# One contraction behind each unit of an attention table, and a quarter's remainders in two portions

## What was changed

From unit 5 on each unit is followed by one contraction, m = n - 5, and by the transposes of the contraction before it. The last contraction of a quarter (m % 4 == 3) is split: its first half comes right behind contraction m - 1, its second half in its own place. A new semaphore, `lower_done`, counts these first halves, and a G2 half that holds a quarter's first two units is freed by it instead of by `o_ps`. Contraction 11's second half and 12 to 15 stand behind the last unit.

The pieces of quarters 0 to 2 are made in four parts: quarter 0, quarter 1, the first 16 batches of quarter 2, and the other 48 of it. A part takes four units' places from unit 10 on (two remainders, two low parts); the low parts of quarter 1 and the third part come behind unit 15. The fourth part comes behind VectorE's first cut, with ScalarE's share before and behind its first `take_h`, and with the low parts behind `variance(0)`; `gather(2)` waits for it. The last set of table rows (m = 15) is written for 8 batches first, and for the other 56 behind the cut. GpSimd sets GG to zero after its first cut instead of before.

```diff
+BEHIND = 5
+FIRST = 16
+PARTS = ((0, 0, NB), (1, 0, NB), (2, 0, FIRST), (2, FIRST, NB))
...
             if half >= G2_RING and n % 2 == 0:
-                eng.wait_ge(o_ps, 4 * ((half - G2_RING) // 2 + 1))
+                if half % 2 == 0:
+                    eng.wait_ge(lower_done, (half - G2_RING) // 2 + 1)
+                else:
+                    eng.wait_ge(o_ps, 4 * ((half - G2_RING) // 2 + 1))
...
-        def contraction_after(n):
-            fg, r = divmod(n, UPF)
-            if fg == 0 or r < 2:
-                return ()
-            m = 4 * (fg - 1) + 2 * (r - 2)
-            return (m, m + 1)
+        def part_at(n):
+            return divmod(n - 2 * BEHIND, 4) if n >= 2 * BEHIND else (0, 4)
+        def part_of_table(ap, p, k):
+            q, b0, b1 = PARTS[p]
+            return ap[:, k, b0:b1, q * FB:(q + 1) * FB]
...
             pool.wait_ge(o_ps, NF * 4)
-            pool.wait_ge(h_tab, NF * 4 * VK)
-            for i in range(RING):
-                pool.memset(GG[i][:], 0.0).then_inc(gg_zero, 1)
+            pool.wait_ge(h_tab, NF * 4 * VK + VK)
...
+            cut(1)
+            pool.wait_ge(cut_pool, 3)
+            for i in range(RING):
+                pool.memset(GG[i][:], 0.0).then_inc(gg_zero, 1)
             pool.wait_ge(gg_zero, RING)
-            cut(1)
             normalise(0)
...
-                if n % UPF in (1, 2) and n > 2 * UPF:
-                    middle(n // UPF - 2, n % UPF - 1)
-                for m in contraction_after(n):
-                    o_evac(m)
+                if n >= BEHIND:
+                    o_evac(n - BEHIND)
+                p, r = part_at(n)
+                if r < 2:
+                    middle(p, r)
+            o_evac(4 * (NF - 1) - 1)
             for k in range(VK):
-                middle(NF - 2, k)
+                middle(2, k)
...
+            middle(3, 0)
             take_h(0)
+            middle(3, 1)
             squares(0)
...
-                if n % UPF == 0 and n >= 2 * UPF:
-                    turn(n - UPF - 1)
-                for m in contraction_after(n):
-                    contract(m, range(VK))
-                    if m % 4:
-                        turn(m - 1)
-            turn(4 * (NF - 1) - 1)
-            for m in range(4 * (NF - 1), 4 * NF):
+                if n >= BEHIND:
+                    m = n - BEHIND
+                    contract(m, range(VK) if m % 4 < 3 else (1,))
+                    if m % 4 == 2:
+                        contract(m + 1, (0,))
+                if n > BEHIND:
+                    turn(n - BEHIND - 1)
+            m = 4 * (NF - 1)
+            contract(m - 1, (1,))
+            turn(m - 2)
+            contract(m, (0,))
+            turn(m - 1)
+            for m in range(4 * (NF - 1) + 1, 4 * NF):
                 contract(m, (0,))
...
+                if i * TB == FIRST:
+                    pe.wait_ge(lo_ok, VK * len(PARTS))
...
-                if n % UPF == 0 and n >= 2 * UPF:
-                    table_rows(n - UPF - 1)
-                if n >= 2 * UPF:
-                    if n % UPF < 2:
-                        remainder(n // UPF - 2, n % UPF)
-                    else:
-                        low(n // UPF - 2, n % UPF - 2)
-                for m in contraction_after(n):
-                    if m % 4:
-                        table_rows(m - 1)
+                p, r = part_at(n)
+                if r < 2:
+                    remainder(p, r)
+                elif r < 4:
+                    low(p, r - 2)
+                if n > BEHIND:
+                    table_rows(n - BEHIND - 1)
...
+            for k in range(VK):
+                low(1, k)
+            table_rows(4 * (NF - 1) - 2)
             table_rows(4 * (NF - 1) - 1)
             for k in range(VK):
-                remainder(NF - 2, k)
+                remainder(2, k)
             one_hot_ids(0)
             one_hot_ids(1)
             for k in range(VK):
-                low(NF - 2, k)
-            for m in range(4 * (NF - 1), 4 * NF):
+                low(2, k)
+            for m in range(4 * (NF - 1), 4 * NF - 1):
                 table_rows(m)
+            table_rows(4 * NF - 1, 0, TB)
...
             cut()
             dve.wait_ge(sel_dve, 2)
+            table_rows(4 * NF - 1, TB, NB)
+            for k in range(VK):
+                remainder(3, k)
             centre(0)
             variance(0)
+            for k in range(VK):
+                low(3, k)
             normalise(0)
```

More of the change, by code:

```diff
@@ L202, in build @@
         gg_ld = [sem(f"gg_ld{i}") for i in range(RING)]
+        lower_done = sem("lower_done")
         gg_zero, gp_hi, gp_ready = sem("gg_zero"), sem("gp_hi"), sem("gp_ready")
@@ L457, in o_evac, with middle @@
                 act.activation(O1[m % 2][:], PS[:, o_bank(m), :], ACT.Relu).then_inc(o_sb, 1)
-            def middle(q, k):
-                act.wait_ge(rem_ok, VK * q + k + 1)
-                act.activation(Hmid[:, k, :, q * FB:(q + 1) * FB], rem[:, k], ACT.Copy).then_inc(mid_ok, 1)
+            def middle(p, k):
+                b0, b1 = PARTS[p][1:]
+                act.wait_ge(rem_ok, VK * p + k + 1)
+                act.activation(part_of_table(Hmid[:], p, k), rem[:, k, b0:b1], ACT.Copy).then_inc(mid_ok, 1)
             for n in range(UNITS):
@@ L675, in contract @@
                         ins.then_inc(o_ps, 1)
+                    elif j == 3:
+                        ins.then_inc(lower_done, 1)
             def turn(m):
@@ L918, in counts_out, with table_rows @@
                                     PS[32 * u:32 * u + NC, 5, :].rearrange("a (b n) -> a n b", n=NC)).then_inc(cnt_sb, 1)
-            def table_rows(m):
+            def table_rows(m, b0=0, b1=NB):
                 fg, j = divmod(m, 4)
@@ L927, in table_rows @@
                     src = PS[:, B_OT + m % 2, :].rearrange("p (f k u b) -> p k u f b", k=VK, u=2, b=NB)[:, k]
-                    dve.tensor_tensor(o, src, e.unsqueeze(3).broadcast_to([P, 2, 2, NB]), ALU.add).then_inc(h_tab, 1)
+                    dve.tensor_tensor(o[:, :, :, b0:b1], src[:, :, :, b0:b1],
+                                      e.unsqueeze(3).broadcast_to([P, 2, 2, b1 - b0]), ALU.add).then_inc(h_tab, 1)
             def mixture_weights(n):
@@ L948, in mixture_weights, with remainder @@
                                                  op0=ALU.mult, op1=ALU.add).then_inc(bias_dve, 1)
-            def remainder(q, k):
-                f = slice(q * FB, (q + 1) * FB)
+            def remainder(p, k):
+                q, b0, b1 = PARTS[p]
                 dve.wait_ge(h_tab, VK * 4 * (q + 1))
@@ L955, in remainder, with low @@
                     dve.wait_ge(lo_ok, VK * (q - 1) + k + 1)
-                dve.tensor_tensor(rem[:, k], Htab[:, k, :, f], upper(Htab[:])[:, k, :, f], ALU.subtract)\
-                   .then_inc(rem_ok, 1)
-            def low(q, k):
-                f = slice(q * FB, (q + 1) * FB)
-                dve.wait_ge(mid_ok, VK * q + k + 1)
-                dve.tensor_tensor(Hlo[:, k, :, f], rem[:, k], Hmid[:, k, :, f], ALU.subtract).then_inc(lo_ok, 1)
+                dve.tensor_tensor(rem[:, k, b0:b1], part_of_table(Htab[:], p, k), part_of_table(upper(Htab[:]), p, k),
+                                  ALU.subtract).then_inc(rem_ok, 1)
+            def low(p, k):
+                b0, b1 = PARTS[p][1:]
+                dve.wait_ge(mid_ok, VK * p + k + 1)
+                dve.tensor_tensor(part_of_table(Hlo[:], p, k), rem[:, k, b0:b1], part_of_table(Hmid[:], p, k),
+                                  ALU.subtract).then_inc(lo_ok, 1)
             bd(0)
```

## What the kernel has to compute

```python
h = weight.T[x]                                  # (64, 128, 64)
h = h + attention(layernorm(h))                  # over the sequence, 8 heads, sigmoid, relu at the end
h = h + mixture_of_experts(layernorm(h))         # 6 experts, the 2 best, three layers each

# attention
attn = sigmoid(einsum('bifh,bjfh->bijh', q, k) * SCALE)
wv   = einsum('bijh,bjfh->bifh', attn, v)
out  = relu(wv.reshape(b * s, f * h) @ Wo)
```

## Where the time went without the edit

| | |
|---|---|
| Time, median of 3 runs | 254.02 us (253.98 to 254.03) |
| Profiled execution, its own time | 255.31 us |
| Span from its first to its last instruction | 253.5 us |
| TensorE busy | 207.6 us (82%) |
| VectorE busy | 161.9 us (64%) |
| ScalarE busy | 104.2 us (41%) |
| GpSimd busy | 79.3 us (31%) |
| Mean granted clock of TensorE | 0.936 |

### Profiler output for the unedited kernel

The page is one execution under the profiler, slowest core; times in us unless marked ns, Lnnn a source line. Parts: engine busy times, 40 slices in busy tenths (PEclk is TensorE's granted clock), DMA queues, the critical chain, the costliest instruction groups (busy, mean ns, idle before and its releaser), DMA issues.

```text
span 253.5 us, 5895 instructions
## 1 busy us (share of the span) xinstructions
PE 207.6 (82%) x2356; PEld 88.8 (35%) x2356; DVE 161.9 (64%) x331; ACT 104.2 (41%) x188; POOL 79.3 (31%) x122
## 2 busy tenths in 40 slices
PE   0677875799799899976257799999899979999882
PEld 0354541234334434336056342525134323222220
DVE  4332852235967777993678688787969684754261
ACT  1238432133543453421253545465373645534430
POOL 4000563333453363005654180624414050101010
PEclk9999999579979999997856799999999999999998
DMA  7550499999999598230012857492909375576611
GB/s 158 126 151 20 127 221 219 243 239 244 233 257 228 142 286 255 76 83 3 6 35 78 219 145 182 124 222 80 222 24 233 79 191 114 133 178 178 144 31 41
DMA packets 26282, 37.85 MB, mean 149 GB/s; under 512 B 15888, under 2 KB 17104, under 8 KB 26256
## 3 DMA queue, kind: packets, MB, share of 16 engines
q1 hardware_dynamic: 19376, 19.92, 32.7%
q0 software_dynamic: 5216, 16.98, 26.3%
q10 hardware_dynamic: 1664, 0.58, 1.1%
HBM read 17.79 MB, written 2.83 MB: 81 GB/s over the span
## 4 chain that ended last, share of the span: by engine, by line
PE 53%; DVE 20%; ACT 8%; DMA 7%; issue 6%; POOL 5%; SPq 0%; DVEq 0%; ACTq 0%
PE PS L671 10%; PE PS L647 9%; PE PS L810 7%; PE PS L781 6%; DMA G<-Gs 5%; PE PS L797 5%; ACT H L485 4%; POOL st L391 4%; DVE lead L1066 3%; DVE Htab L928 2%; PE PS L683 2%; PE PS L723 2%; PE PS L821 2%; DVE nrm L1035 2%; DVE st L1029 2%
## 5 line engine op out<-in xcount | busy, mean ns | idle before, releaser
L228 POOL DMA_DIRECT2D G<-Gs x64 | 33.4, 529 | 61.0 <-ACT Gs L469 55.5
L647 PE MATMUL PS<-A,BD 32*32 32x256 f32 x1024 | 35.7, 404 | 9.4 <-ACT Gs L469 7.3
L1045 DVE SCALAR_TENSOR_TENSOR H2g<-PS,nb_s,WB 128x1024 f32<-128x1024 f32 x24 | 30.8, 1282 | 12.2 <-PE PS L797 12.1
L485 ACT ACTIVATE H<-PS,b_s 128x512 f32<-128x512 f32 x48 | 30.3, 681 | 17.4 <-PE PS L781 17.3
L972 DVE COPY Gs<-PS 128x512 f32<-128x512 f32 x32 | 20.9, 686 | 20.9 <-PE PS L647 11.5
L671 PE MATMUL PS<-G,cnt 128*64 128x512 f32 x128 | 32.7, 645 | 0.0
L469 ACT ACTIVATE Gs<-PS 128x512 f32<-128x512 f32 x32 | 17.6, 595 | 32.9 <-PE PS L647 28.9
L797 PE MATMUL PS<-H,W2s 64*64 64x512 f32 x192 | 26.1, 614 | 4.2 <-ACT H L485 4.2
L781 PE MATMUL PS<-X,W1s 64*128 64x512 f32 x96 | 28.0, 662 | 0.7 <-ACT H L485 0.7
L810 PE MATMUL PS<-H2g,W3s 128*64 128x512 f32 x96 | 25.4, 615 | 0.4 <-DVE H2g L1045 0.4
L647 PEld LDWEIGHTS PS<-A,BD 32*32 32x32 f32 x1024 | 16.2, 106 | 25.7 <-issue 11.1
(11 more groups left out here) (112 smaller groups left out, 300.2 us busy)
## 6 DMA issues: line engine op xcount, KB each, us to landing
G<-Gs POOLq DMA_DIRECT2D x64, 256.0 KB, 6.7
WB<-gate_scratch SPq DMA_DIRECT2D x48, 256.0 KB, 5.0
xb<-ids_scratch SPq DMA_DIRECT2D x8, 256.0 KB, 3.6
h_out<-Y SPq DMA_DIRECT2D x8, 256.0 KB, 3.9
GG<-gate_scratch SPq DMA_DIRECT2D x64, 12.0 KB
vo_scratch<-VOs SPq DMA_DIRECT2D x2, 256.0 KB, 2.1
VOr<-vo_scratch SPq DMA_DIRECT2D x4, 128.0 KB, 3.0
wk_s<-wk SPq DMA_DIRECT2D x2, 128.0 KB, 4.5
```

What stands on the lines that cost most here:

```text
L228: eng.dma_start(G2[half % G2_RING][first::8, :, :], Gs[n % GS_RING][:, m, :]).then_inc(sent[n % GS_RING][m], 16)
L485: ins = act.activation(H1[q][:, u * HT:(u + 1) * HT], PS[:, B_L1 + u, :], ACT.Relu, bias=b1_s[:, u, q:q + 1])
L647: ins = pe.matmul(PS[32 * x:32 * x + 32, B_G + i, w * NV:(w + 1) * NV], BD[n % BD_RING][rows, x].rearrange("p c f -> p (c f)")[:, w::2], A ...
L1045: dve.scalar_tensor_tensor(out=H2g[q][:], in0=two_banks(l2_bank(q)), scalar=nb2_s[:, q:q + 1], in1=WB[s % RING][:, q, :], op0=ALU.max, op1 ...
```

## A guess before measuring

TensorE, with units waiting for bank copies, was taken to pace the table stage. The first gather coming 5.4 us earlier, less 0.2 for sharing, took 5.2 off the 254.02 us median: 248.8 us, range 246.4 to 252.0.

## On the chip

Change in run time: -1.2%.

The changed kernel takes 250.90 us (median of four runs, 250.08 to 252.21) against 254.03 (253.98 to 254.41): ratio 0.988, 95% interval 0.983 to 0.992. That is 3.1 us less; 248.8 was forecast, 5.2 less. The sign is right, the size is not. The profiled execution took 250.74 us.

What follows compares the result with a forecast made beforehand.

Steps and rivals of the forecast that it cites:

- The interleaving: Table stage: a contraction behind every unit hides the bank copies, so unit 15 ends 4.6 us earlier, at 92.2.
- VectorE sets the pace: Rival, late units: sharing costs VectorE 0.5 us a unit, 3.0 less 1.1 of slack; 250.7 us, chance 0.08.
- the change doesn't do what it says: Rival, table stage: units still wait for bank copies and the 8.2 us stay; 253.5 to 254.0 us, chance 0.04.
- About 0.5 to 0.9 us of slack: Table stage: units 11 and 15 land that long before the contractions reading them, at 3.94 us a unit.
- the transfers set the pace: Rival, table stage: at 4.3 us a unit, unit 15 lands 2.7 us late for TensorE; 251.5 us, chance 0.10.
- the queue is not empty: Table stage start: unit 6 goes out near 58 us, but unit 5 lands only at 61.2, so transfers continue.
- the slow stretch at the start: Table stage start: TensorE waits for unit 3 and its clock stays at 1.2 GHz, costing 2.1 us.
- The tail: Unit 15 to first gather: TensorE's order sets the end, 17.5 us, putting the gather at 109.7, 5.4 earlier.
- All this costs nothing: Behind the first gather: postponed remainders, low parts, rows and cast fit into idle time, before any sharing charge.
- the charge of 0.2: Behind the first gather: 0.2 us for postponed remainders sharing SBUF access with GpSimd's first cut.
- The rival made from it: Rival, behind the first gather: shared access strictly in turn costs 0.7 us, not 0.2; 249.3 us, chance 0.04.
- I take the same off the median: Final sum: the 5.2 us lost from the profiled span also comes off the 254.02 us median, giving 248.8.

Runs made afterwards that it cites:

- contraction 0 later: Changed kernel with contraction 0 moved from behind unit 5 to behind unit 6; 251.75 us, and 250.19 us in a second run.
- Interleaving only: Changed kernel with the new contraction order, but third quarter and last table rows whole and GG zeroed first, as before the change; 251.05 us.
- before again: The kernel before the change, unedited, run and profiled a second time; 253.16 us.
- Low parts later: Changed kernel with the two postponed low parts moved behind the second centring and the second variance; 249.90 us.
- both later: Changed kernel with contraction 0 behind unit 6 and the postponed low parts in later VectorE gaps; 248.37 us, and 248.19 us again.

## Review

### Why the prediction was right in sign and 2 us too low

**The interleaving: right in kind.** TensorE paced the stage, units waited for copies, and one contraction behind each unit hides them. The price list was right: a unit 1.43, no unit late behind VectorE. "VectorE sets the pace" and "the change doesn't do what it says" are out. Over all profiles the table stage is 68.6 in the old order (three profiles) and 65.1 in the new (five, without the edit to contraction 0): 3.5 less.

**"About 0.5 to 0.9 us of slack" of the transfers: the first mis-sized term.** The slack is negative. In four of five profiles of the new order the second half of a quarter's first contraction waits, by 0.89, 0.78, 1.20 and 1.44 us; in the fifth only the second half of contraction 12 does (0.64). The step had misread a row: to unit 11's last issue (80.8) it added 3.3 us, the least of its four transfers, and this is the first one's. The last one takes longer, in the profile before:

```profile
L228 POOL DMA_DIRECT2D G<-Gs x1: 527/527/527, 80.8 to 80.8; - x1
...
DMA to landing us min/median/max: 4.6/4.6/4.6
```

So unit 11 landed by 85.4 and not 84.1, the pace was (85.4 - 52.6)/8 = 4.10 a unit and not 3.94, and by the step's own sum unit 15 lands at 102.5 (52.6 + 12 x 4.10 = 101.8, and 0.7 for late issues), 1.0 behind its reader at 101.5. The pace from unit 4 to 11 is 4.10 to 4.22 us in the three profiles of the old order and 4.05 to 4.30 in the five of the new one. In the old order no contraction came so early that it waited for them. The rival "the transfers set the pace" (4.3 us a unit) is thus in part true of the changed kernel.

The step also said that, unit 5 landing at 61.2, "the queue is not empty" when unit 6 goes out. But with unit 6 held back there is less in the queue: unit 5, issued at 44.1 to 47.9, lands within 10.2 to 12.0 us in the profile after, by about 58, and the windows show the queue low at 55 to 57. The forecast had taken the mean pace and not followed the queue through its start. This gap alone doesn't explain the waits, since with it closed ("contraction 0 later") TensorE waited again; how much of them is the gap's is open. Together with the slow stretch at the start (5.0 us, 2.5 lost, where 2.1 was taken) this makes 40.68 out of the forecast's 39.5: 0.89 + 0.4 = 1.3 against 1.2 missing.

**The tail: right.** TensorE sets its end, VectorE waits up to 0.61 us before rows; a mean of 17.57 in three profiles, 17.5 forecast. "Interleaving only" shows that this needs the portions.

**"All this costs nothing", and the charge of 0.2: the second mis-sized term.** From the first gather to the end the mean is 137.8 before (two profiles) and 138.9 after (three): 1.1 and not 0.2. By the second step's logits the kernel after is 1.6 behind the mean of the two profiles before, and 0.4 of this is won back later. The 1.6 has three pieces. *The low parts.* From centring to normalisation the kernel after takes 6.11 us (112.69 to 118.80), and "before again" 4.93: 1.2 more. The step looked at VectorE alone, whose 2.13 us of idle time do hold the low parts. But that idle time *is* GpSimd's work for the normalisation, and this work is slowed beside them, from 1.92 to 3.03 us. "Low parts later" undoes it. *The remainders.* They were to lie under a gather of 2.73 us. In the kernel after the gather ran at the full clock, and centring came 2.97 us behind its start: 0.6 earlier than the 3.54 of the profile before, 0.6 later than the 2.38 of "before again", because ScalarE's cast and the two remainders end later than such a gather; on the mean of the two this is nothing. *Step 1*, 0.37 more (8.47 against 8.10), goes with the slow clock from 114 to 138 us:

```profile
114.00:138.00 24.00, 16.42 (x177) 11.85 (x174) 17.56 (x49) 8.04 (x17) 14.31 (x19) 0.50 0.21 55
```

TensorE's transposes of the second step's normalised rows and its first router products, before and then after:

```profile
132.94 0.66 PE L734 MATMUL PS<-cst,nrm 128*128 128x128 f32 x4 [1.39 <-DVE nrm L1035]
134.28 0.64 PE L746 MATMUL PS<-X,R 64*32 64x256 f32 x8 [0.30 <-ACT X L511]
```

```profile
128.17 1.11 PE L759 MATMUL PS<-cst,nrm 128*128 128x128 f32 x4 [1.39 <-DVE nrm L1063]
129.97 1.08 PE L771 MATMUL PS<-X,R 64*32 64x256 f32 x8 [0.47 <-ACT X L525]
```

They take 0.45 and 0.44 us longer; part of this is hidden, since the second router products then wait for ScalarE for 0.59 us and not 1.12. All profiles with both portions and low parts in their first place have 8.46 or 8.47 here, so this isn't chance of one execution, but why the clock is slow there isn't shown.

The Trainium skill, "GPSIMD Engine Reference", section Key points, says that GpSimd shares its SBUF interfaces with VectorE and contends with Vector instructions that have two SBUF inputs. The trace agrees: beside such subtractions GpSimd's own subtraction takes 1.10 us (0.61 alone), its cast 1.00 (0.42 to 0.47 later) and the power 2.22 (1.67 later). The rival made from it priced the remainders and left out the low parts, as the forecast did.

**"I take the same off the median".** The profiled execution of before had been 1.3 us above its median, and its second profile has a span of 248.9 and not 253.5. This step did not add to the error, since the stage distances give the same 3.1 as the medians (3.5 + 0.7 - 1.1), but it would have, had the two first profiles simply been subtracted: 253.5 - 248.9 = 4.6.

The sum by its terms: 1.1 us too much for the interleaving, 0.9 too little for the part behind the gather; 5.2 - 2.0 = 3.2. That the medians agree with the distances to 0.1 us is partly luck, since other medians here are good to 1 to 1.5 us only.

**Still open**: why the clock stays at 0.50 for all of 114 to 138 us in the kernel after, while "before again" has stretches at 1.00 there; why the first gather is at full clock in some executions and not in others; how much of the 2 us of "both later" is the edits', for its intervals overlap with those of the kernel after; and how the waits divide between the transfers' own pace and the gap at the start.

### What to carry to other kernels

Idle time of an engine is a place for postponed work only if whatever ends that idle time isn't slowed by it: look at which engine it waits for, and at whether the two share a path to memory. When an order is evened out, follow the transfer queue through the moved issues one by one, above all at the start, and take a landing from the last transfer's own row, not from the least of a group: 1.3 us misread there turned a wait into slack. And profile the kernel before twice, where a term of the sum is a single stall: here one stall of 3.68 us was 2.53 in the next execution.

### What the runs showed of the hardware that was not expected

- Beside VectorE's two-operand subtractions GpSimd's instructions lose about half a microsecond each, the small ones as much as the large: from 0.24 to 0.81 us for one on 128x8 numbers, from 1.68 to 2.22 for the power, from 0.61 to 1.10 for a 128x256 subtraction.
- The same first gather of the same kernel runs at 1.2 GHz in one execution and at 2.4 in another, which moves all that follows by 1.15 us (8.46 or 7.31 to the normalisation).
- Filling TensorE's gaps postponed its slow stretch rather than prevented it, in the one execution profiled: the granted clock was 1.00 from 116 to 139 us and 0.50 from 139 to 149, and the second place was the dearer.
- The first transfer of the table goes out between 25.8 and 28.0 us in thirteen profiles, with nothing changed ahead of it, and the table stage of one kernel varies by 2.7 us (63.34 to 66.02).
